# Running 41 of 56 expert tiles inside the node loop of a one-core graph and mixture-of-experts kernel

**Trace summary.** One profiled execution on the slowest core, in us unless ns is written; L12 is line 12 of the kernel. 1 busy time (PEld: TensorE's weight loads), 2 busy tenths in 40 slices (PEclk: granted clock), 3 DMA queues, 4 the chain that ended last, 5 costly groups with the idle time before them and its releaser, 6 DMA issues. The chain is left out here.

```text
span 2099.5 us, 45490 instructions
## 1 busy us (share of the span) xinstructions
PE 1521.4 (72%) x13173; PEld 1208.8 (58%) x13174; DVE 1327.2 (63%) x4116; ACT 629.1 (30%) x1345; POOL 1147.3 (55%) x1093
## 2 busy tenths in 40 slices
PE   1469766666666666666666666526999999999996
PEld 1247554445444544554445444411899989999896
DVE  6955465656665666666666666647666666666664
ACT  1424222222222222222222222225333333333332
POOL 0546677777777777777777777422122222222223
PEclk9779866666666666666666666658999999999998
DMA  6654343443343434444433444228232233322232
GB/s 189 233 152 140 114 119 116 119 118 118 115 122 116 119 118 119 120 118 118 121 117 119 117 123 118 77 84 289 47 50 43 48 50 50 50 45 47 49 50 25
DMA packets 140158, 220.62 MB, mean 105 GB/s; under 512 B 22832, under 2 KB 107370, under 8 KB 140006
## 3 DMA queue, kind: packets, MB, share of 16 engines
q0 software_dynamic: 62016, 139.20, 26.7%
q1 hardware_dynamic: 74372, 78.29, 11.6%
q10 hardware_dynamic: 3746, 2.83, 0.5%
HBM read 170.69 MB, written 49.54 MB: 105 GB/s over the span
## 5 line engine op out<-in xcount | busy, mean ns | idle before, releaser
L467 POOL DMA_INDIRECT got<-xn_table,idx x832 | 823.9, 990 | 295.4 <-issue 226.7
L1033 PE MATMUL bank<-hot,got 128*128 128x64 f16 x4992 | 264.5, 215 | 334.8 <-DMA got<-xn_table,idx 172.5
L1033 PEld LDWEIGHTS bank<-hot,got 128*128 128x128 f16 x4992 | 221.3, 112 | 404.2 <-DMA got<-xn_table,idx 207.2
L1421 POOL DMA_INDIRECT out_dram<-yg,toki x112 | 174.3, 1557 | 485.2 <-DVE yg L1582 457.0
L1656 PE MATMUL bank<-w2h,hhl 128*128 x1792 | 302.4, 273 | 0.0
L1459 ACT ACTIVATE h<-bank,b 128x256 f32<-128x256 f32 x448 | 182.2, 475 | 230.0 <-PE bank L1642 229.7
L1642 PE MATMUL bank<-xh,w1h 128*128 128x256 f16 x896 | 245.5, 274 | 2.0 <-DVE xl L1558 2.0
L1642 PE MATMUL bank<-xl,w1h 128*128 128x256 f16 x896 | 245.4, 274 | 0.0
L1642 PE MATMUL bank<-xh,w1l 128*128 128x256 f16 x896 | 245.4, 274 | 0.0
L1656 PE MATMUL bank<-w2l,hhl 128*128 x896 | 244.2, 273 | 0.0
L1656 PEld LDWEIGHTS bank<-w2h,hhl 128*128 128x128 f16 x1792 | 175.3, 98 | 20.3
(11 more groups left out here) (291 smaller groups left out, 2790.1 us busy)
## 6 DMA issues: line engine op xcount, KB each, us to landing
xe<-slots SPq DMA_DIRECT2D x56, 260.0 KB, 3.0
got<-xn_table,idx POOLq DMA_INDIRECT x832, 2.8
acc<-in_x_dram SPq DMA_DIRECT2D x6, 1024.0 KB, 16.3
xn_table<-got SPq DMA_DIRECT2D x12, 512.0 KB, 3.0
stage<-in_L_ffn_W_dram SPq DMA_DIRECT2D x6, 1024.0 KB, 8.8
xin<-xn_table SPq DMA_DIRECT2D x48, 128.0 KB
xn_in<-xn_table SPq DMA_DIRECT2D x48, 128.0 KB
x_in<-in_x_dram SPq DMA_DIRECT2D x48, 128.0 KB
```

Of the source, the lines that this page charges most:

```text
L467: pool.indirect_dma_start(out=got[h][:, k, :], out_offset=None, in_=xn16_table[:, :], in_offset=bass.IndirectOffsetOnAxis(ap=idx[h][:, k:k ...
L1033: return pe.matmul(o, lhsT, rhs, start=start, stop=stop, **kw)
L1421: pool.indirect_dma_start(out=out[:, :], out_offset=bass.IndirectOffsetOnAxis(ap=toki[h][:, a:a + 1], axis=0), in_=yg[:, h, a, :], in_offs ...
```

**Timings so far.**

- measured time: 2,097.2 us
- span of the profiled execution: 2,099.5 us
- TensorE busy: 1,521.4 us, 72%
- VectorE busy: 1,327.2 us, 63%
- ScalarE busy: 629.1 us, 30%
- GpSimd busy: 1,147.3 us, 55%
- DMA: 220.62 MB, mean 105 GB/s

**Task.**

```python
# 6250 nodes of 256 values, 106250 edges sorted by dst
xn = layernorm(x)
# gnn: gather, weigh and sum neighbours, two 256x256 products, leaky relu, unit length
nb = segment_sum(edge_weight[:, None] * xn[src], dst, N)
g = xn @ W1.T + b1 + (nb + nb * xn) @ W2.T + b2
g = where(g >= 0, g, 0.2 * g); g = g / norm(g)
# mix: linear attention (softmax of q per head, of k over the nodes), then Wout and a layer norm
x = x + g + mix(xn)
# ffn: 8 experts, each node takes the top 2 of 8
t = layernorm(x)
top_p, top_idx = top_k(softmax(t @ Wr + br), 2); w = top_p / top_p.sum(-1)
xe = layernorm(t) * ln_g[e] + ln_b[e]
y[e] = gelu(xe @ ffn_W1[e] + ffn_b1[e]) @ ffn_W2[e] + ffn_b2[e]     # 256 -> 1024 -> 256
x = x + sum over the two experts of w * y[e]
```

**Change tried.** There is now one stage instead of two. Eight node iterations (0 to 7) each also load one expert's weights, split them, and store the parts in tables in HBM. From iteration 8 on, VectorE selects after each node tile the expert with the most unserved slots, and one tile of 256 of its slots is run in the next node iteration; the weights of that tile (2 MB) are streamed from the tables into one of two buffers, the rows from the slots, and b2 is broadcast. Gated result rows are stored in a table, `ytab`, and VectorE notes where each node's rows lie there (`locate`). After the last node tile the remaining slots are listed and 15 more tiles run, and beside them the rows of the table are gathered, two per node, added to the output and stored. The results of the 15 tiles are added at the very end with accumulating indirect DMAs. The high part of the hidden values is now written by ScalarE instead of VectorE, and in the node iterations the router shares a PSUM bank with the side product. Cut to its core:

```diff
     xn16_table = nc.dram_tensor("xn16_table", (N, 2 * D), F16, kind="Internal").ap()
     slots = nc.dram_tensor("slots", (NEXP * CAP + 2 * P, ROW), F32, kind="Internal").ap()
-    with ExitStack() as ctx:
-        base = ctx.enter_context(nc.sbuf_tensor("base", [P, NEXP], F32))
-        pid = ctx.enter_context(nc.sbuf_tensor("pid", [P, 1], F32))
-        ident = ctx.enter_context(nc.sbuf_tensor("ident", [P, P], F32))
-        padrow = ctx.enter_context(nc.sbuf_tensor("padrow", [P, 2, ROW], F32))
-        banks = [ctx.enter_context(nc.psum_tensor(f"bank{i}", [P, 512], F32)) for i in range(8)]
-        stage0 = ctx.enter_context(nc.sbuf_tensor("stage0", [P, 2 * KC * H], F32))
...
+        def tile_weights1(s, h):
+            sp.wait_ge(s_sel, s + 1)
+            e = sp.value_load(seli[0:1, bass.ds(s, 1), 1:2].rearrange("p a b -> p (a b)"), min_val=0, max_val=NEXP - 1)
+            if not (isinstance(s, int) and s == 0):
+                sp.wait_ge(s_H, 4 * s - 3)
+            sp.dma_start(wb[h][:, 0:2 * W1N], wtab1[bass.ds(e * P, P), :]).then_inc(s_wt1[h], 16)
+            return e
+        def tile_weights2(s, h, e):
+            if not (isinstance(s, int) and s == 0):
+                sp.wait_ge(s_Y, s)
+            sp.dma_start(wb[h][:, 2 * W1N:2 * W1N + 2 * W2N], wtab2[bass.ds(e * P, P), :]).then_inc(s_wt2[h], 16)
+            if not (isinstance(s, int) and s == 0):
+                sp.wait_ge(s_y1, s)
+            sp.dma_start(b2b[:, h, :], ffn_b2.rearrange("e d -> (e d)")[bass.ds(e * D, D)].partition_broadcast(P)).then_inc(s_b2[h], 16)
+        def tile_rows(s, h):
+            r = sp.value_load(seli[0:1, bass.ds(s, 1), 0:1].rearrange("p a b -> p (a b)"), min_val=0, max_val=ZROW)
+            if not (isinstance(s, int) and s == 0):
+                sp.wait_ge(s_T, s)
+                sp.wait_ge(s_gt, s)
+            if isinstance(s, int) and s >= NSEL:
+                sp.wait_ge(s_pads, 16 * NEXP)
+            for k in range(2):
+                sp.wait_ge(s_sc[k], 16 * NT + 16 if isinstance(s, int) and s >= NSEL else 16 * s + 16 * SEL0 + 16)
+            sp.dma_start(xe[:, h, :, :], slots[bass.ds(r, 2 * P), :].rearrange("(a p) d -> p a d", p=P)).then_inc(s_xe[h], 16)
+        def y_store(j, h):
+            sp.wait_ge(s_yg, j + 2)
+            sp.dma_start(ytab[bass.ds(j * 2 * P, 2 * P), :].rearrange("(a p) d -> p a d", p=P), yg[:, h, :, :]).then_inc(s_ys[h], 16)
+        def expert_store(e):
+            sp.wait_ge(s_wl, e + 1)
+            sp.wait_ge(s_pb, e + 1)
+            if not (isinstance(e, int) and e == NEXP - 1):
+                expert_load(e + 1)
+            sp.dma_start(wtab1[bass.ds(e * P, P), :], wb[1][:, 0:2 * W1N]).then_inc(s_wst, 16)
+            sp.dma_start(wtab2[bass.ds(e * P, P), :], wb[1][:, 2 * W1N:2 * W1N + 2 * W2N]).then_inc(s_wst, 16)
...
+        def node(n, s=None, sh=0, j=None, jh=0, e=None):
+            last = isinstance(n, int) and n == FULL
+            if not last:
+                xn_load(n + 1)
+            if s is not None:
+                tile_weights2(s, sh, tile_weights1(s, sh))
+            if not last:
+                x_load(n + 1)
+            node_store(n)
+            if s is not None:
+                tile_rows(s, sh)
+            if j is not None:
+                y_store(j, jh)
+            if e is not None:
+                expert_store(e)
...
+        sp.wait_ge(s_wst, 32 * NEXP)
+        node(SEL0, s=0)
+        with sp.Fori(0, (FULL - 2 - SEL0) // 2) as u:
+            for k in range(2):
+                node(2 * u + (SEL0 + 1 + k), s=2 * u + (1 + k), sh=(1 + k) % 2, j=2 * u + k, jh=k)
+        node(FULL - 1, s=NSEL - 2, sh=(NSEL - 2) % 2, j=NSEL - 3, jh=(NSEL - 3) % 2)
+        node(FULL, s=NSEL - 1, sh=(NSEL - 1) % 2, j=NSEL - 2, jh=(NSEL - 2) % 2)
...
         with pool.Fori(CTX_IT + 3, EIT) as i:
-            gathers(i, 0)
-            scatters(i - (CTX_IT + 3))
+            gathers(i, 0, lambda: scatters(i - (CTX_IT + 3)))
             gathers(i, 1)
...
+        pool.wait_ge(s_list, 2)
+        for h in range(2):
+            pool.wait_ge(s_ys[h], 16 + 16 * -(-(NSEL - h) // 2))
+        for t in range(NT):
+            rows, b = rows_of(t), t % NB
+            if t >= NB:
+                pool.wait_ge(s_cst[b], CS0[b] + 16 * (t // NB))
+            for k in range(2):
+                pool.indirect_dma_start(out=comb[0:rows, b, k, :], out_offset=None, in_=ytab[:, :],
+                                        in_offset=bass.IndirectOffsetOnAxis(ap=idxc[0:rows, 2 * t + k:2 * t + k + 1], axis=0)
+                                        ).then_inc(s_cg[b], 16)
...
+        for k in range(NPOST):
+            pool.wait_ge(s_yg, NSEL + k + 2)
+            if k:
+                pool.wait_ge(s_add, 32 * k)
+            for a in range(2):
+                pool.indirect_dma_start(out=out[:, :], out_offset=bass.IndirectOffsetOnAxis(ap=toki[:, k, a:a + 1], axis=0),
+                                        in_=late[k][:, a, :], in_offset=None, compute_op=ALU.add).then_inc(s_add, 16)
...
+        def high1(e, c):
+            if c == 0:
+                act.wait_ge(s_w0, 32 * e + 32)
+                if isinstance(e, int) and e == 0:
+                    act.wait_ge(s_lnc, 2)
+                else:
+                    act.wait_ge(s_wst, 32 * e)
+            act.activation(wb[1][:, c * H:(c + 1) * H], stage0[:, c * H:(c + 1) * H], ACT.Copy,
+                           scale=g64[:, c, bass.ds(e, 1)]).then_inc(s_wh, 1)
+        def high2(e):
+            act.activation(wb[1][:, 2 * W1N:2 * W1N + W2N], stage0[:, W1N:W1N + W2N], ACT.Copy, scale=WSCALE).then_inc(s_wh, 1)
+        def gelu(j, q, hq, hhq, bank):
+            if q == 0:
+                act.wait_ge(s_hl, j + 1)
+                act.wait_ge(s_Y, j + 1)
+            act.wait_ge(s_H, 4 * j + q + 2)
+            for c in range(2):
+                last = act.activation(hq[:, 2 * q + c, :], bank[:, c * 2 * P:(c + 1) * 2 * P], ACT.Gelu,
+                                      bias=b1[:, bass.ds(e8[0] + (2 * q + c), 1)], scale=1.0 / WSCALE)
+            last.then_inc(s_gelu, 1)
+            act.wait_ge(s_gelu, 4 * j + q + 3)
+            act.activation(hhq[:, 2 * q:2 * q + 2, :], hq[:, 2 * q:2 * q + 2, :], ACT.Copy).then_inc(s_hh, 1)
...
+        def select(s):
+            ch = Chain(dve, s_selc, s * (PICK + LOCATE))
+            picked = sef[:, bass.ds(s, 1), :].rearrange("p a b -> p (a b)")
+            dve.wait_ge(s_rk, s + SEL0)
+            ch(dve.tensor_tensor(left[:, 0, :], base[:, :], cur[:, :], ALU.subtract))
+            ch(dve.scalar_tensor_tensor(out=left[:, 1, :], in0=left[:, 0, :], scalar=float(NEXP), in1=iota8[:, :],
+                                        op0=ALU.mult, op1=ALU.add))
+            ch(dve.reduce_max(best[:, :], left[:, 1, :], axis=X))
+            ch.did(dve.tensor_scalar(oh256[:, :], left[:, 1, :], best[:, 0:1], float(2 * P), op0=ALU.is_equal, op1=ALU.mult))
+            ch.did(dve.scalar_tensor_tensor(out=pick[:, 0, :], in0=left[:, 1, :], scalar=best[:, 0:1], in1=cur[:, :],
+                                            op0=ALU.is_equal, op1=ALU.mult))
+            ch(dve.scalar_tensor_tensor(out=pick[:, 1, :], in0=left[:, 1, :], scalar=best[:, 0:1], in1=iota8[:, :],
+                                        op0=ALU.is_equal, op1=ALU.mult))
+            ch.did(dve.reduce_sum(picked, pick[:, :, :], axis=X))
+            ch(dve.tensor_tensor(cur[:, :], cur[:, :], oh256[:, :], ALU.add))
+            dve.tensor_copy(seli[:, bass.ds(s, 1), :].rearrange("p a b -> p (a b)"), picked).then_inc(s_sel, 1)
+            assert ch.n == PICK, ch.n
...
+        def locate(s):
+            ch = Chain(dve, s_selc, s * (PICK + LOCATE) + PICK)
+            ro = sef[:, bass.ds(s, 1), 0]
+            dve.wait_ge(s_sel, s + 1)
+            ch.did(dve.tensor_scalar(at_[:, 0:1], ro, float(2 * P), None, op0=ALU.add))
+            ch.did(dve.tensor_scalar(at_[:, 1:2], ks[:, bass.ds(s, 1)], ro, -float(YZ), op0=ALU.subtract, op1=ALU.add))
+            ch(dve.tensor_scalar(found[:, :], slotall[:, :], ro, None, op0=ALU.is_ge))
+            ch(dve.scalar_tensor_tensor(out=found[:, :], in0=slotall[:, :], scalar=at_[:, 0:1], in1=found[:, :],
+                                        op0=ALU.is_lt, op1=ALU.mult))
+            ch(dve.scalar_tensor_tensor(out=found[:, :], in0=slotall[:, :], scalar=at_[:, 1:2], in1=found[:, :],
+                                        op0=ALU.add, op1=ALU.mult))
+            ch(dve.tensor_tensor(idxf[:, :], idxf[:, :], found[:, :], ALU.add))
+            assert ch.n == LOCATE, ch.n
...
+        def split_x(j, h, hi, lo, bank, loads, seen):
+            dve.wait_ge(s_xe[h], 16 * loads)
+            dve.wait_ge(s_T, j + 2)
+            dve.wait_ge(s_H, seen)
+            hi, lo = hi.rearrange("p c n -> p (c n)"), lo.rearrange("p c n -> p (c n)")
+            dve.tensor_copy(hi, bank[:, :]).then_inc(s_xh, 1)
+            dve.wait_ge(s_xh, j + 1)
```

(180 more changed lines are left out.)

841 lines of the change are left out of this document (392 added, 449 removed).

**Forecast.** GpSimd's indirect DMA issue was taken to bound the node stage before; afterwards three engines stand near 23 us. Nodes end near 1,634 us, + 20 + 195 + 50 = 1,899 us; predicted 1,900 us, range 1,820 to 2,010.

**Effect.** Change in run time: +6.2%.

The changed kernel took 2,227.6 us (median of four runs, 2,224.2 to 2,230.3) against 2,096.6 us: a ratio of 1.0621 (95% interval 1.0608 to 1.0633), 131 us slower. The prediction was 1,900 us.

The account below looks back on a forecast made before the run.

Parts of the forecast that it names:

- the price of the overlap: Node iterations: +5.7 us for each of 41 carrying a tile (234 us), +3.5 us for each of eight preparing (28 us).
- What the change removes: Behind the nodes: 41 tiles at 10.9 us (447 us) and some 85 us of expert preparation go.
- The tile iteration, forecast 29 us: Node iterations carrying a tile: 29 us instead of 23.3 us, +5.7 us 41 times, 234 us.
- three engines near 23 us: Tile iterations: GpSimd 23.3 us, TensorE 15 + 10.7 us, VectorE 23 us, waiting for each other in order.
- the feared cause: Tile iterations: gathers late behind the streamed weights, part of the slower case, chance 0.08.
- The prediction's way to a slower kernel: Tile iterations of 34 us or more, clock at 0.65, gathers late behind weights: about 2,115 us; chance of slower 0.08.
- A preparing iteration, forecast +3.5 us: Eight node iterations that each prepare an expert: +3.5 us each, 28 us.
- The end, forecast 265 us behind the nodes: After the nodes: about 20 us until tiles start, 195 us for 15 tiles, some 50 us of scatters sticking out.
- the forecast 13: Last 15 tiles: 13 us each rather than 10.9, from DMA queues loaded by streamed weights and combined nodes; 195 us.
- 50 were forecast: Kernel's end: remaining accumulating scatters, 15 pairs at 3.1 us plus completion, stick out some 50 us.
- 20 were forecast: Directly behind the nodes: about 20 us for the last tile, lists and row loads.
- 1,634: End of the node iterations: 1,372 us plus 262 us for the added tile and preparing work, near 1,634 us.

Follow-up runs that it names:

- three edits: Changed kernel with high parts split late in preparing iterations, edge sums and locating before the down-product wait, and pair loop written out: 1,980.8 us.

**Why the prediction was wrong.**

The prediction said 1,900 us, faster than the 2,097 us of before; the kernel took 2,228 us. **The main cause is a ring of waits in the node iterations.** Each iteration that carries a tile takes 31.8 us on average instead of 23.3 us, and a preparing one about 35 us, while TensorE is busy only 73%, VectorE 67% and GpSimd 58% of the time. With three edits that leave every engine's work as it is, and only change when it is done or write the loop out, the kernel took 1,980.8 us, 247 us less and 5.7% below the kernel before. The step of the prediction that failed is the price of the overlap: it put 5.7 us on a tile iteration, 3.5 us on a preparing one and took 265 us for what comes behind the nodes; measured were 8.5 us, some 11.5 us and 413 us.

- **What the change removes** was sized about rightly, though no run measures it alone. The expert part of the kernel before took 10.9 us per tile and some 85 us of preparation. Behind the last node tile 718 us became 413 us, although what stayed there grew too.
- **The tile iteration, forecast 29 us, takes mostly 29.7 and 35.1 us in turn** (64.8 us a pair). That three engines near 23 us would wait for each other was right; how much was not. Two parts of it were not in the sum.
  - The way back of the loop. Its body now holds two iterations, and VectorE stood still 4.1 us on average (73.2 us in 18 times) each time it began again. From the branch at the body's end to VectorE's next instruction it is 3.3 to 3.9 us; in the preparing iterations of the same kernel and in the kernel before, with one iteration in the body, it is at most 0.3 us. The pause lies in the ring: TensorE waits 5.5 us, and its granted clock is then 0.50, the lower of its two levels (1.2 GHz), for 6.4 us. With the loop written out the kernel took 2,059.9 us, 168 us less, an iteration 27.1 us, at a clock of 1.00. A part of these 168 us is the down product, 5.4 instead of 7.1 us, and the pause alone does not explain it: with all three edits it took 7.1 us again, without a pause.
  - The order of VectorE's work. The edge sums and the locating stood behind the wait for the down product, though they don't need it. With them in front the kernel took 2,119.7 us, 108 us less. On top of the other two edits it gave only some 20 us (247 - 168 - 58).
- **The streamed weights were the feared cause and are not it.** The prediction's way to a slower kernel was an iteration of 34 us with the clock at 0.65 and the gathers late behind the weights. The length nearly came; the reasons did not. The clock was 0.88, GpSimd waited for its indices from VectorE, and with weight loads of 1/32 of the size the node tiles ended at 1,814.9 instead of 1,815.2 us.
- **A preparing iteration, forecast +3.5 us, took some 11.5 us more than before.** ScalarE waited, seven times and 82.3 us in all, for the previous expert's store to land before it could write that buffer, and the copy that VectorE and TensorE needed stood behind it in its order. With the splitting of the first table put at the end of ScalarE's work a preparing iteration took 25.5 us and the kernel 2,169.5 us, 58 us less.
- **The end, forecast 265 us behind the nodes, took 413 us.** A tile took about 19.5 us instead of the forecast 13. The chain that ended last, from 1,900 to 2,060 us (start, us, what), shows one round of it:

```profile
1924.97 7.58 PE bank L1544 x60
1932.61 0.57 issue
1933.18 0.42 DVE acc L1519
1933.63 0.49 DVE acc L1521
1934.14 1.11 SPq L548
1935.29 0.43 SPq L542
...
1937.26 4.99 DMA arena<-slots
1942.38 1.09 PE bank L1788 x4
1943.47 8.54 PE bank L1544 x60
```

  After a down product VectorE makes a sum of the combination (L1519, L1521), SyncE stores it and loads the next (L548, L542), and only then issues the load of the rows (`arena<-slots`), which lands in 5 to 7 us. TensorE stands idle for it, 55.2 us in nine waits in this window, with three quarters of an up product done. Without the combination a tile took about 15.7 us and the kernel 2,119.2 us, 108 us less. With weight loads of 1/32 of the size the end was some 45 us shorter: here, and not in the node iterations, the stream costs something. The accumulating scatters wait for the whole combination and then for each other, one pair in 6.4 us (2,143.3 to 2,149.7 us in this chain):

```profile
2143.30 1.54 POOL out_dram L690
2145.15 3.84 DMA out_dram<-got,dabT
2149.03 0.71 issue
2149.74 1.55 POOL out_dram L690
```

  They begin at 2,126.6 us and end the kernel at 2,228 us; TensorE is done at 2,145 us. So 83 us stick out, where 50 were forecast. From the last node store to the first of these tiles 55 us passed (1,815.2 to 1,870.2), of which TensorE was idle 24.8 us in one piece, where 20 were forecast.

The errors add up: the nodes ended 181 us later than forecast (1,815 for 1,634) and the end was 148 us longer (413 for 265), together 329 us, the distance from 1,900 to the profiled 2,228.5 us. The 181 us are about 41 tile iterations at 2.8 us and eight preparing ones at 8 us above forecast. All four engines' loops were written out together, but the trace shows which one paused: at the end of the pair loop's body ScalarE and SyncE went on within 0.3 us of the branch, TensorE at once, and only VectorE stood still. Not settled is what lowers the clock in a down product.

On the page "TensorE: Matmul & The Clock Gate" of the Trainium skill, the section "Loop structure matters more than you think" says that a long wait for a DMA ahead of a matmul lets TensorE go cold, so that the matmul runs at the lower clock. This trace agrees for a wait for VectorE: the granted clock is 0.50 behind 5.5 us of idle time, and 1.00 in the kernel without that gap.

**What to carry to other kernels.**

When work is moved under a stage with idle engines, adding the busy times gives a floor and not a forecast: trace the ring from one iteration to the next through every in-order engine, and price what stands in it, also what stands there only by its place in the program. On each engine, put work that needs nothing ahead of the wait for the late product, and never put the write of a buffer whose store is still in flight ahead of a copy that others need. Before a loop body is made longer, look at what the engines do at the way back to its start, and if there is a pause that TensorE waits out, count the lower clock behind it too.

**What the runs showed of the hardware.**

- The way back of a loop can cost an engine nearly 4 us. In the changed kernel VectorE's first instruction behind the branch of the pair loop came 3.3 to 3.9 us after it, 18 times; the trace records some 327 instructions of VectorE, its sequencer's included, in a pass of that body. With one iteration in the body (125 recorded in the changed kernel's preparing iterations, 116 in the kernel before) it was at most 0.3 us, and the written-out loop, with no branch, has no such pause. TensorE, with some 956 recorded in a pass of its pair loop (weight loads included), showed no pause.
- The Trainium skill, "Advanced Engine Details and Errata", section "ISA Cache", gives each engine's instruction cache as 32 KB (128 KB on TensorE) with two cache lines of 256 instructions. The recorded 327 are more than one such line and fewer than two, so this figure alone does not decide whether the body still fits, and no run here shows the cache itself.
- The pause cost more than its own length. TensorE waited 5.5 us, and the granted clock was 0.50 for the 6.4 us behind it; written out, the pair of iterations took 10.6 us less for a pause of 4.3 us. Of these, 3.3 us are in the two down products, whose clock the pause alone does not explain.
- The granted clock can be low in the same 48 matmuls with or without that pause: 7.1 us in the changed kernel (0.75 and 0.76 in their windows), 5.4 us with the loop written out, 7.1 us with all three edits.
- 64 GB/s of weight traffic more or less (173 or 109 GB/s) beside the gathers did not move the node iterations at all, in a kernel whose iterations are set by waits.
